# Filling the second layer's maxima phase with its key units, and pipelining the first layer's rounds, in a two-layer gated cross-attention kernel

## The chip, the cores and the metric

The kernel runs on all eight cores of one Trainium2 chip. Each core takes one of eight batch entries (100 queries of width 512, 722 context rows) and all the weights; no core talks to another. The metric is the device time in microseconds (us) of the slowest core. The weights are read from HBM by every core, in f32.

## The reference, cut to what matters

```python
x = x + tanh(g_xattn[0]) * attention0(layernorm(x), ctx)        # 16 heads of 32
x = x + tanh(g_ffn[0]) * ffn0(layernorm(x))                     # ternary weights, 8-bit activations
x = x + tanh(g_xattn[1]) * attention1(layernorm(x), ctx, ctx)   # temperature of each head from its scores
x = x + tanh(g_ffn[1]) * experts(layernorm(x))                  # 8 experts, 24 of 100 rows each
# ffn0: scale = 1 / clip(mean(abs(w)), 1e-5); w -> clip(round(w * scale), -1, 1) / scale
#       out = bitlinear(silu(bitlinear(x, w_gate)) * bitlinear(x, w_up), w_down)
# attention1: scores = Q K^T / sqrt(32)
#       mean_sim = scores.mean(), max_sim = scores.max(axis=-1).mean(), var(softmax(scores)).mean()
#       -> MLP with two gelu layers -> t;  attn = softmax(Q K^T / (2 t)) @ V
# experts: top 24 rows of each expert, h = silu(x Wg) * (x Wu), x_e = h Wd, weighted scatter back
```

## The kernel before, in words

The kernel has two stages. `trunk_stage` computes both attentions and the ternary feed-forward block; `mixture_stage` computes the experts. The expert weights are 96 pieces of 1 MiB (gate, up and down; four of each for each of eight experts). They go through a ring of 22 places of 1 MiB each, named by `MOE_SLOTS`. Seven places (0 to 6) are the ring's own and also carry the trunk's weights. Thirteen (7 to 19) lie over memory of the trunk: 7 to 9 over the first layer's keys and values (`KT0`, `VT0`), 10 to 14 over the split context and the value weights (`ctxT`, `W1`), 15 and 16 over the key weights (`W0`), 17 to 19 over the ternary weights. Two (20, 21) lie over scratch of the attention. All loads are issued by SyncE (SP) in one queue in written order; before each load it waits until the place is free (`released`). Trunk weights are loaded in the order of `PLAN`, where ("f", n) are the twelve pieces of the ternary block, ("w", n) the key and value weights of both layers, ("wq", n) and ("wo", n) the query and output weights.

A key or value projection is cut into 28 units of 12 matmuls (`unit`): 8 key units (362 or 360 columns) and 6 value units (512 columns) for each layer, named K0, V0, K1, V1 by their first number. A unit needs a PSUM bank, and its result is copied out by ScalarE (ACT): `keys_out`, `values_out`. Key units of layer 1 are counted in `k_act`.

Work of the trunk in order, after the keys of layer 0:

1. First maxima phase: for each of 16 heads TensorE (PE) makes scores (`first_score`), in pairs of heads with three sets of banks, and VectorE (DVE) takes their maximum. After each pair PE runs 11 matmuls of units (`fill`): value units of layer 0, then the first two key units of layer 1. DVE and ACT also work on the ternary weights here: `magnitude` (sum of absolute values of a piece), `round_piece` on DVE and `ternary` on ACT. The scale of a matrix needs all four magnitudes, then a sum over the partitions by a matmul (`sum_partitions`). A place of the ring is free when `ternary` is done with it.
2. Rounds of layer 0 (`Turned`): eight rounds, each with `scores` on PE, `exponentials` on ACT and `weigh` on PE. Every second round a group of four heads is divided on DVE (`divide`) and projected with the output weights (`project`). `scores(n)` waits for the exponentials of round n-1. The order on PE is scores(n), eight matmuls of key units K1+3 to K1+7, sometimes a projection, weigh(n). One value bank is used.
3. Residual, normalisation, ternary block with value units of layer 1 between, residual, normalisation, queries of layer 1.
4. Second maxima phase: 16 heads in four sets of banks; PE makes scores, DVE takes maxima and squares the exponentials of 11 heads, ACT makes exponentials and squares 5 heads. PE has no other work here.
5. A small MLP, the last value unit, and the rounds of layer 1, in the order scores(n), weigh(n-1) with two value banks.

Then `mixture_stage` picks rows and works through the pieces in a fixed order; each piece's place is loaded again when its matmuls are done (`w_used`).

## Time and profile before

| | us |
|---|---|
| median of 3 runs | 491.7 (491.35 to 493.17) |
| profiled execution, slowest core | 495.0 |
| its span, first to last instruction, core 3 | 493.1 |
| spans of the eight cores | 481.0 to 493.1 |
| PE, DVE, ACT busy | 402.4, 155.4, 153.6 |
| mean granted PE clock, core 3 | 0.81 |
| DMA bytes, mean rate over the span | 124.67 MB, 253 GB/s |

Times in the rows below are microseconds from the span's start on core 3. In a timeline row the first number is the start, the second the length, and "x" counts the instructions merged into it; a bracket gives the idle time before the row and what ended it. Pipelined matmuls overlap, so the start of the next row is a better end than start plus length. The clock is a share of full speed: 1.00 is 2.4 GHz and 0.50 is 1.2 GHz.

### The profile page before, as it was taken

Reading aid. Unit: us, or ns where it says so; the run is one execution under the profiler, and the core shown is the slowest. Engines: PE = TensorE matmul, PEld = TensorE weight load, DVE = VectorE, ACT = ScalarE, POOL = GpSimd, SP = SyncE. Lnnn points to the kernel's source line nnn. Section 1 sums busy time; section 2 is a strip of 40 time slices with the busy share of each in tenths; the row PEclk is TensorE's granted clock in tenths of the full one; section 3 lists DMA queues with packets and bytes.
Section 4 is the critical chain, followed back from the end, with each engine's and each line's share of the span. In section 5 each row is a group of like instructions: output and inputs, shape, how many; then the busy total and the mean of one; then the engine's idle time right before and its main releaser. Section 6 shows DMA issues by size and latency. Waiting matters only on the chain.

```text
span 493.1 us, 7521 instructions; the slowest of 8 cores (481.0 to 493.1 us)
## 1 busy us (share of the span) xinstructions
PE 402.4 (82%) x3189; PEld 241.0 (49%) x3189; DVE 155.4 (32%) x295; ACT 153.6 (31%) x248; POOL 7.6 (2%) x30
## 2 busy tenths in 40 slices
PE   2989998397688797875599999878779888779695
PEld 2975667285456453753455454434324324325261
DVE  2436687264672695213411212101000101000100
ACT  3374465266753385333121221110110101101100
POOL 1000000001001000002000000000000000000000
PEclk9999899799989755698589999977676576576756
DMA  7796362256399900860689999999999999999990
GB/s 186 233 337 235 102 223 106 86 169 178 137 300 332 374 13 1 259 256 23 237 242 313 344 337 341 342 337 345 323 340 330 343 344 334 350 330 336 335 341 21
DMA packets 19452, 124.67 MB, mean 253 GB/s; under 512 B 3084, under 2 KB 3220, under 8 KB 4700
## 3 DMA queue, kind: packets, MB, share of 16 engines
q1 hardware_dynamic: 19420, 124.20, 75.1%
q8 instruction: 25, 0.41, 0.3%
q14 instruction: 7, 0.06, 0.0%
HBM read 123.99 MB, written 0.20 MB: 252 GB/s over the span
## 4 chain that ended last, share of the span: by engine, by line
DMA 27%; PE 22%; DVE 1%; SPq 1%; ACT 1%; issue 0%
DMA ring<-in_moe_gate 27%; PE moe_gu L1144 8%; PE moe_fb L1167 8%; PE moe_rb L1144 2%; PE moe_yb L1144 1%; PE moe_ob L1182 1%; SPq L1380 1%; PE moe_gu L1128 1%; PE moe_fb L1136 0%; PE moe_yb L1116 0%; DVE work L1269 0%; PE moe_rb L1111 0%; ACT KT L1221 0%; DVE best L1268 0%; DVE x L1308 0%
## 5 line engine op out<-in xcount | busy, mean ns | idle before, releaser
L1144 PE MATMUL moe_gu<-ring,xe 128*32 128x512 f32 x512 | 84.9, 744 | 16.7 <-DMA ring<-in_moe_gate 14.1
L1167 PEld LDWEIGHTS moe_fb<-both,KT 128*128 128x128 f32 x512 | 75.3, 233 | 33.8 <-issue 31.9
L1291 DVE COPY KT<-moe_gu 128x512 f32<-128x512 f32 x32 | 22.1, 692 | 203.7 <-PE moe_gu L1144 203.7
L1167 PE MATMUL moe_fb<-both,KT 128*128 128x24 f32 x512 | 78.5, 305 | 0.4 <-ACT KT L1227 0.4
L1227 ACT COPY KT<-moe_gu 128x512 f32<-128x512 f32 x32 | 18.6, 586 | 114.1 <-PE moe_gu L1144 114.1
L489 PE MATMUL trunk_big<-w,ctxT 128*128 128x512 f32 (+1 forms) x144 | 42.3, 441 | 0.0
L1144 PEld LDWEIGHTS moe_gu<-ring,xe 128*32 128x32 f32 x512 | 13.1, 121 | 51.1 <-issue 48.2
L489 PEld LDWEIGHTS trunk_big<-w,ctxT 128*128 128x128 f32 (+1 forms) x144 | 27.2, 198 | 10.3 <-issue 4.5
L1144 PE MATMUL moe_rb<-ring,hT 128*32 128x512 f32 x128 | 23.5, 829 | 7.8 <-DMA ring<-in_moe_down 7.8
L249 ACT ACTIVATE work<-trunk_big 128x1200 f32<-128x1200 f32 x16 | 18.7, 1170 | 33.2 <-PE trunk_big L241 33.2
L1144 PE MATMUL moe_yb<-ring,hT 128*32 128x512 f32 x128 | 21.8, 760 | 7.2 <-DMA ring<-in_moe_down 7.2
L1233 ACT ACTIVATE sg<-moe_fb 128x96 f32<-128x96 f32 x32 | 8.0, 250 | 62.8 <-PE moe_fb L1167 62.8
L513 PE MATMUL trunk_big<-ctxT,w 128*128 128x362 f32 x96 | 18.8, 364 | 9.0 <-ACT ctxT L665 9.0
L699 ACT ACTIVATE tern<-ring,neg_round 128x2048 fp8e4<-128x2048 f32 x12 | 23.9, 1998 | 6.9 <-DVE ring L849 6.9
L513 PEld LDWEIGHTS trunk_big<-ctxT,w 128*128 128x128 f32 x96 | 18.6, 218 | 9.0 <-issue 9.0
L627 PE MATMUL trunk_big<-KT,QM 32*100 32x361 f32 x64 | 19.8, 712 | 2.8 <-ACT work L793 2.0
L274 DVE RECIPROCAL rden<-trunk_big 128x100 f32<-128x100 f32 x8 | 6.3, 783 | 41.0 <-PE trunk_big L266 41.0
L486 PE MATMUL trunk_big<-ctxT,w 128*128 128x362 f32 (+1 forms) x96 | 19.1, 340 | 0.0
L793 ACT ACTIVATE work<-trunk_big,tops 100x722 f32<-100x722 f32 x16 | 13.6, 855 | 12.3 <-DVE tops L985 12.3
L266 PE MATMUL trunk_big<-work,V 128*32 128x100 f32 (+1 forms) x384 | 12.9, 268 | 5.5 <-ACT work L249 4.1
L881 DVE TENSOR_REDUCE tops<-trunk_big 100x1 f32<-100x722 f32 x16 | 14.1, 905 | 10.5 <-PE trunk_big L536 10.3
L486 PEld LDWEIGHTS trunk_big<-ctxT,w 128*128 128x128 f32 x96 | 15.5, 188 | 2.0 <-issue 1.1
(192 smaller groups left out, 409.2 us busy)
## 6 DMA issues: line engine op xcount, KB each, us to landing
ring<-in_moe_gate SPq DMA_DIRECT2D x32, 1024.0 KB, 32.3
ring<-in_moe_up SPq DMA_DIRECT2D x32, 1024.0 KB, 32.4
ring<-in_moe_down SPq DMA_DIRECT2D x32, 1024.0 KB, 32.7
ring<-in_ffn SPq DMA_DIRECT2D x12, 1024.0 KB, 9.2
ring<-in_kv SPq DMA_DIRECT2D x3, 1024.0 KB, 17.8
ring<-in_wq SPq DMA_DIRECT2D x2, 1024.0 KB, 11.9
ring<-in_wo SPq DMA_DIRECT2D x2, 1024.0 KB, 12.0
ring<-in_ctx SPq DMA_DIRECT2D x4, 361.0 KB, 8.2
```

What stands on the lines that cost most here:

```text
L249: self.nc.scalar.activation(self.S.ET[:, n % 2].rearrange("p g t q -> p g (t q)"), self.banks[:, :, 0:CHUNKS * NQ], ACT.Exp).then_inc(self ...
L486: last = nc.tensor.matmul(bank[:, 0:cols.stop - cols.start], w[:, sw, i * D + o * P:i * D + (o + 1) * P], ctxT[:, sc, i, cols], start=star ...
L489: last = nc.tensor.matmul(bank[0:SIZES[g], :], ctxT[:, sc, i, g * P:g * P + SIZES[g]], w[:, sw, i * D:(i + 1) * D], start=start, stop=stop)
L513: last = nc.tensor.matmul(unit_bank(u)[:, 0:cols.stop - cols.start], W[0][:, sw, i * D + o * P:i * D + (o + 1) * P], ctxT[:, sc, i, cols], ...
L627: last = nc.tensor.matmul(head_banks(h)[0:NQ, half, 0:KHALF], S.QM[r:r + DH, c, 0, :], KT1[r:r + DH, c, half * KHALF:(half + 1) * KHALF], ...
L699: nc.scalar.activation(tern[:, n, k, :], piece("f", 4 * n + k), ACT.Sign, bias=S.neg_round[:], saturate=False).then_inc(tern_ready, 1)
L793: nc.scalar.activation(S.junk[0:NQ, n % NE_BUF, :].rearrange("p (s k) -> p s k", s=2), head_banks(n)[0:NQ, :, 0:KHALF], ACT.Exp, bias=S.to ...
L881: nc.vector.tensor_reduce(S.tops[0:NQ, h // HPC, h % HPC, 0:1].unsqueeze(2), bank[0:NQ, :, 0:KHALF], axis=AXY, op=ALU.max, negate=True).th ...
L1144: last = nc.tensor.matmul(bank[t * ST:(t + 1) * ST, :], operand(t), w[:, t * BANK:(t + 1) * BANK], start=start, stop=stop)
L1167: last = nc.tensor.matmul(fb[:, p % 2, at:at + CAP], parts[:, 2 * (p % 2) + k, t * P:(t + 1) * P], both[:], start=True, stop=True)
L1227: nc.scalar.copy(parts[:, 2 * (p % 2), :], gu[:, 2 * p % 3, :]).then_inc(gate_out, 1)
L1291: nc.vector.tensor_copy(parts[:, 2 * (p % 2) + 1, :], gu[:, (2 * p + 1) % 3, :]).then_inc(up_out, 1)
```

## The change

The value units of layer 0 alone fill the first maxima phase, 8 matmuls after each pair of heads instead of 11. Key units K1 and K1+1 run between that phase and the rounds of layer 0 (before: K1+2). The rounds of layer 0 have no fill; they take the order of layer 1's rounds, with two value banks (`rounds`). Units K1+2 to K1+7 move to the second maxima phase: after each pair of heads PE runs up to 14 of their matmuls, in banks 6 and 7, so the heads have three sets of banks instead of four. Heads 0, 4, 8 and 12 wait for the keys of their group to be copied out. ACT copies a unit out after the exponentials of head 1, 3, 5, 7, 9 and 11. ACT squares 4 heads, DVE 12.

The second ternary matrix gets its scale in the first maxima phase (head 12) instead of during the rounds, so more of its magnitudes and roundings move; the third gets it by a matmul in round 6. The split of value weights w2 moves to heads 13 and 15 on DVE. Places are ordered anew: the output weights wo0 go to place 2 (free after w2's split) and ahead of f10 and f11, which go to places 4 and 3 (free after ternary pieces 5 and 6). The feed-forward buffers move from places 15 and 16 to places 7 and 8; places 15 and 16 now hold key weights until the second maxima phase. Between the first attention and the end of the trunk the queue is: piece 1, wo1, pieces 2 to 5, after the ternary block 6 to 11, after the last unit 12 to 18 (before: 13 to 18).

```diff
-MOE_SLOTS = [6, 0, 1, *AFTER_FIRST, 2, 3, *AFTER_FFN, *AFTER_VALUES, 5, 4, *AFTER_SECOND]
+MOE_SLOTS = [6, 9, 0, 1, 4, 3, *(7, 8, 17, 18, 19), 5, *range(10, 17), 2, 20, 21]
...
-        ("f", 8, 0), ("f", 9, 1), ("f", 10, 2), ("wo", 0, 4), ("f", 11, 3), ("w", 3, 5)]
-LATER = [("wq", 1, 5), ("wo", 1, 4)]
+        ("f", 8, 0), ("f", 9, 1), ("wo", 0, 2), ("f", 10, 4), ("f", 11, 3), ("w", 3, 5)]
+LATER = [("wq", 1, 5), ("wo", 1, 2)]
...
+COMPLETED = [*range(K0, V0), *range(V0, K1), K1, K1 + 1, *range(V1, V1 + 5), *range(K1 + 2, V1), V1 + 5]
...
-        T0 = Turned(nc, S, m, "at0", 0, KT0, VT0, S.QM, big[:, 0:4, :], [big[:, 4, :]], y0, piece("wo", 0), arrived("wo", 0))
+        T0 = Turned(nc, S, m, "at0", 0, KT0, VT0, S.QM, big[:, 0:4, :], [big[:, 4, :], big[:, 5, :]], y0, piece("wo", 0), arrived("wo", 0))
...
-        SETS = NE_BUF = 4
-        SQUARES_ACT = [h for h in range(NH) if h % 3 == 2]
+        NE_BUF = 4
+        SQUARES_ACT = [h for h in range(NH) if h % 4 == 2]
...
-        SUM_HEAD, SUM_UNITS, SUM_AT = 4, {K1 + 3: 1, K1 + 7: 2}, 400
-        FILL_FROM, FILL_TO, FILL = V0 + 1, K1 + 2, 11
-        ROUND_FROM, ROUND_FILL = K1 + 3, 8
-        ACT_PIECES = {0: (0, 1, 2), 1: (0, 1), 2: (0,)}
+        SUM_HEADS, SUM_AT, SUM_ROUND = {4: 0, 12: 1}, 400, 6
+        VALUE_FILL, KEY_FILL, SETS = 8, 7, 3
+        ACT_PIECES = {0: 3, 1: 3, 2: 2}
...
+                at, end = (V0 + 1) * UNIT_MM, K1 * UNIT_MM
                 for p in range(NH // 2):
                     first_score(2 * p)
                     first_score(2 * p + 1)
-                    fill(at, min(end, at + FILL))
-                    at = min(end, at + FILL)
+                    fill(at, min(end, at + VALUE_FILL))
+                    at = min(end, at + VALUE_FILL)
...
-                unit(K1 + 2)
+                unit(K1)
+                unit(K1 + 1)
                 pe.wait_ge(v_act, KC)
-                for n in range(DC * ROUNDS):
-                    T0.scores(pe, n)
-                    at = ROUND_FROM * UNIT_MM + n * ROUND_FILL
-                    fill(at, min(V1 * UNIT_MM, at + ROUND_FILL))
-                    if n >= ROUNDS and n % ROUNDS == 0:
-                        T0.project(pe, n // ROUNDS - 1)
-                    T0.weigh(pe, n)
-                unit(V1, 0, UNIT_MM // 2)
-                T0.project(pe, DC - 1)
+                def rounds(T, before_last):
+                    for n in range(DC * ROUNDS + 1):
+                        if n < DC * ROUNDS:
+                            T.scores(pe, n)
+                        if n >= 1:
+                            T.weigh(pe, n - 1)
+                        if n >= ROUNDS + 2 and n % ROUNDS == 0:
+                            T.project(pe, n // ROUNDS - 2)
...
+                        if T is T0 and n == SUM_ROUND:
+                            pe.wait_ge(*unit_left(K1))
+                            sum_partitions(2, unit_bank(K1)).then_inc(sum_mm, 1)
+                    before_last()
+                    T.project(pe, DC - 1)
+                def start_of_values():
+                    pe.wait_ge(sum_out, 1)
+                    unit(V1, 0, UNIT_MM // 2)
...
+                at, end = (K1 + 2) * UNIT_MM, V1 * UNIT_MM
                 for h in range(NH):
...
-                    if h == 3:
-                        pe.wait_ge(*unit_left(V1 + 4))
+                    if h % HPC == 0:
+                        pe.wait_ge(*unit_left(K1 + 2 * c + 1))
                     if h >= SETS:
                         pe.wait_ge(first_exp, h - SETS + 1)
...
+                    if h % 2 == 1:
+                        fill(at, min(end, at + 2 * KEY_FILL))
+                        at = min(end, at + 2 * KEY_FILL)
...
+                for n in range(DC * ROUNDS):
+                    T0.exponentials(act, n)
+                    if n < 4:
+                        ternary(1, n)
+                    elif n == 4:
+                        magnitude(2, 1)
                     elif n == 5:
                         w_high_halves(3)
...
                     if n in SQUARES_ACT:
                         square(n)
+                    for u in range(K1 + 2, V1):
+                        if ((u - K1 - 1) * UNIT_MM - 1) // (2 * KEY_FILL) * 2 + 1 == n:
+                            keys_out(u)
...
                     if h == 3:
                         magnitude(0, 3)
-                    if h in (5, 7, 9, 11):
-                        round_piece(0, (h - 5) // 2)
-                    if h == 8:
-                        w_rest_half(2, 0)
-                    if h == 10:
-                        w_rest_half(2, 1)
+                    if h in (5, 7, 8, 10):
+                        round_piece(0, (5, 7, 8, 10).index(h))
+                    if h == 11:
+                        magnitude(1, 3)
+                    if h in (13, 15):
+                        w_rest_half(2, (h - 13) // 2)
...
-                    if h == 2:
+                    if h == 13:
```

## Rows read from the trace of the kernel before

**Rows 1.** Page, clock granted to PE in 40 slices of 12.3 us, in tenths
```profile
PEclk9999899799989755698589999977676576576756
```
**Rows 2.** Busy times by stretch: us, PE, PEld, DVE, ACT, POOL, clock, DMA share, GB/s
```profile
247.00:485.00 238.00, 206.61 (x1290) 100.12 (x1286) 27.37 (x64) 31.46 (x72) 0.00 (x0) 0.77 0.97 327
```
**Rows 3.** Timeline of the DMA issues on SP: output weights, first reloaded expert place
```profile
88.79 0.33 SPq L392 DMA_DIRECT2D ring<-in_wo  x1
...
247.05 0.33 SPq L1380 DMA_DIRECT2D ring<-in_moe_gate  x1
```
**Rows 4.** Timeline of PE, first maxima phase to the first round
```profile
42.85 2.83 PE L489 MATMUL trunk_big<-w,ctxT 128*128 128x512 f32 x11
...
48.88 4.37 PE L489 MATMUL trunk_big<-w,ctxT 128*128 128x512 f32 x11
53.18 1.47 PE L536 MATMUL trunk_big<-KT,QM 32*100 32x361 f32 x8
...
72.55 2.24 PE L486 MATMUL trunk_big<-ctxT,w 128*128 128x362 f32 x12
74.72 0.41 PE L235 MATMUL trunk_big<-top_parts,ones_r 32*128 32x300 f32 x4
74.96 0.82 PE L241 MATMUL trunk_big<-QM,KT 32*128 32x100 f32 x24
```
**Rows 5.** Timeline of DVE, first maxima phase
```profile
44.59 2.27 DVE L830 TENSOR_REDUCE abs_part<-ring 128x1 f32<-128x2048 f32 x1
...
49.81 1.28 DVE L849 TENSOR_SCALAR ring<-ring,w_scale 128x2048 f32<-128x2048 f32 x1
54.67 1.73 DVE L881 TENSOR_REDUCE tops<-trunk_big 100x1 f32<-100x722 f32 x2 [3.58 <-PE trunk_big L536]
...
59.63 1.22 DVE L816 TENSOR_TENSOR w<-ring,w 128x1024 fp32r<-128x1024 f32 x1
...
71.81 0.18 DVE L891 COPY tops<-tops 100x16 f32<-100x16 f32 x1
```
**Rows 6.** Timeline of PE, rounds of layer 0: first projection, a weigh, last projection
```profile
93.87 2.00 PE L283 MATMUL trunk_big<-ring,xn 128*100 128x512 f32 x2 [7.80 <-DMA ring<-in_wo]
...
99.93 0.72 PE L266 MATMUL trunk_big<-work,V 128*32 128x100 f32 x24
...
121.50 1.10 PE L283 MATMUL trunk_big<-ring,xn 128*100 128x512 f32 x2
```
**Rows 7.** Timeline of ACT in a round of layer 0: exponentials, then a ternary piece
```profile
98.55 1.17 ACT L249 ACTIVATE work<-trunk_big 128x1200 f32<-128x1200 f32 x1 [9.79 <-PE trunk_big L241]
99.62 1.99 ACT L699 ACTIVATE tern<-ring,neg_round 128x2048 fp8e4<-128x2048 f32 x1
```
**Rows 8.** Timeline of DVE, normalisation after the first attention
```profile
125.80 0.17 DVE L151 RECIPROCAL norm_small<-norm_small 100x1 f32<-100x1 f32 x1 [0.85 <-ACT norm_small L147]
```
**Rows 9.** Timeline of PE: second maxima phase begins, ends; first round of layer 1
```profile
163.58 1.50 PE L627 MATMUL trunk_big<-KT,QM 32*100 32x361 f32 x16 [0.67 <-DVE QM L201]
...
188.72 0.90 PE L216 MATMUL trunk_big<-ident,tops 100*128 100x100 f32 x4 [3.25 <-ACT work L793]
...
198.35 1.48 PE L241 MATMUL trunk_big<-QMs,KT 32*128 32x100 f32 x24
```
**Rows 10.** Timeline of DVE and ACT: a square, exponentials, a square, a key unit's copy
```profile
175.03 0.89 DVE L976 CUSTOM_DVE_ANT_0 work<-work 100x722 f32<-100x722 f32 x1
...
166.09 0.86 ACT L793 ACTIVATE work<-trunk_big,tops 100x722 f32<-100x722 f32 x1 [8.74 <-DVE tops L985]
...
168.76 0.81 ACT L787 ACTIVATE work<-work 100x722 f32<-100x722 f32 x1
...
81.85 0.56 ACT L682 ACTIVATE KT<-trunk_big,cols 128x360 f32<-128x360 f32 x1
```
**Rows 11.** One score matmul: first phase, second phase from 168.6 (ns min/median/max)
```profile
L536 PE MATMUL trunk_big<-KT,QM x64: 459/462/543, 37.3 to 69.6; 32*100 32x361 f32 x64
...
L627 PE MATMUL trunk_big<-KT,QM x43: 535/803/918, 168.3 to 184.7; 32*100 32x361 f32 x43
```

More of the change, by code:

```diff
@@ L75 @@
 FIRST_KEYS_ACT, FIRST_KEYS_DVE = (0, 6, 2, 4), (1, 7, 3, 5)
+COMPLETED = [*range(K0, V0), *range(V0, K1), K1, K1 + 1, *range(V1, V1 + 5), *range(K1 + 2, V1), V1 + 5]
+DONE = {u: n + 1 for n, u in enumerate(COMPLETED)}
+UNIT_BANK = {**{u: u for u in range(V0)}, **{u: 6 + u % 2 for u in range(V0, K1)}, K1: 7, K1 + 1: 6, V1: 7, V1 + 1: 4, V1 + 2: 7, V1 + 3: 6, V1 + 4: 7,
+             **{u: 6 + u % 2 for u in range(K1 + 2, V1)}, V1 + 5: 6}
+SAME_BANK = {u: [v for v in COMPLETED[:n] if UNIT_BANK[v] == UNIT_BANK[u]] for n, u in enumerate(COMPLETED)}
 class Mem:
@@ L308, in trunk_stage @@
         first_sets = [big[:, 2 * k:2 * k + 2, :] for k in range(3)]
[L309 removed]
+        tops0, y0 = big[:, 5, :], big[:, 6, :]
         def piece(kind, n):
@@ L348, in unit_bank @@
         def unit_bank(u):
-            return big[:, u if u < V0 else 6 + u % 2, :]
+            return big[:, UNIT_BANK[u], :]
         def unit_left(u):
@@ L360, in trunk_stage @@
                     ("wq", 0): (Q.q_mm, 1), ("wq", 1): (Q.q_mm, 2), ("wo", 0): (T0.y_mm, 1), **{("f", n): (tern_ready, n + 1) for n in range(12)}}
-        SUM_HEAD, SUM_UNITS, SUM_AT = 4, {K1 + 3: 1, K1 + 7: 2}, 400
-        FILL_FROM, FILL_TO, FILL = V0 + 1, K1 + 2, 11
-        ROUND_FROM, ROUND_FILL = K1 + 3, 8
-        ACT_PIECES = {0: (0, 1, 2), 1: (0, 1), 2: (0,)}
-        def completed(first, per_step, step):
-            return [u for u in range(first, V1) if ((u - first + 1) * UNIT_MM - 1) // per_step == step]
+        SUM_HEADS, SUM_AT, SUM_ROUND = {4: 0, 12: 1}, 400, 6
+        sum_mm = sem("sum_mm")
+        VALUE_FILL, KEY_FILL, SETS = 8, 7, 3
+        ACT_PIECES = {0: 3, 1: 3, 2: 2}
         MEAN = 1.0 / (INNER * D)
@@ L474, in unit @@
                     if first == 0:
-                        pe.wait_ge(*unit_left(u - 2))
+                        if SAME_BANK[u]:
+                            pe.wait_ge(*unit_left(SAME_BANK[u][-1]))
                     bank = unit_bank(u)
@@ L491, in unit @@
                     if end == UNIT_MM:
-                        if u in SUM_UNITS:
-                            last = sum_partitions(SUM_UNITS[u], bank)
                         last.then_inc(kv_mm, 1)
@@ L536, in first_score @@
                         last = nc.tensor.matmul(bank[0:NQ, half, 0:KHALF], S.QM[r:r + DH, c, 0, :], KT0[r:r + DH, c, half * KHALF:(half + 1) * KHALF], start=True, stop=True)
-                    if h == SUM_HEAD:
-                        last = sum_partitions(0, bank[:, 0, :])
+                    if h in SUM_HEADS:
+                        last = sum_partitions(SUM_HEADS[h], bank[:, 0, :])
                     last.then_inc(score0_mm, 1)
@@ L575, in _ @@
                 pe.wait_ge(xq_ready, 1)
+                pe.wait_ge(*unit_left(V1 + 1))
                 for c in range(DC):
@@ L648, in _ @@
                 pe.wait_ge(v_act, 2 * KC)
-                for n in range(DC * ROUNDS + 1):
-                    if n < DC * ROUNDS:
-                        T1.scores(pe, n)
-                    if n >= 1:
-                        T1.weigh(pe, n - 1)
-                    if n >= ROUNDS + 2 and n % ROUNDS == 0:
-                        T1.project(pe, n // ROUNDS - 2)
-                T1.project(pe, DC - 1)
+                rounds(T1, lambda: None)
             @block.scalar
@@ L726, in _ @@
                 ternary(0, 0)
+                ternary(0, 1)
                 values_out(V0 + 3)
-                ternary(0, 1)
+                magnitude(1, 1)
+                ternary(0, 2)
                 values_out(V0 + 4)
-                ternary(0, 2)
-                magnitude(1, 1)
+                magnitude(1, 2)
+                ternary(0, 3)
+                w_high_halves(2)
                 values_out(V0 + 5)
-                ternary(0, 3)
+                magnitude(2, 0)
                 keys_out(K1)
                 keys_out(K1 + 1)
-                keys_out(K1 + 2)
-                magnitude(2, 0)
-                def between_rounds(n):
-                    if n in (2, 3, 4):
-                        ternary(1, n - 2)
+                for n in range(DC * ROUNDS):
[4 more added lines that the diff above has]
+                        magnitude(2, 1)
                     elif n == 5:
                         w_high_halves(3)
-                    elif n == 6:
-                        ternary(1, 3)
-                for n in range(DC * ROUNDS):
-                    T0.exponentials(act, n)
-                    for u in completed(ROUND_FROM, ROUND_FILL, n):
-                        keys_out(u)
-                    between_rounds(n)
                 table_of(ACT.Sqrt)
@@ L832, in sum_pieces @@
                 def sum_pieces(n):
-                    on_act = sum(len(ACT_PIECES[k]) for k in range(n + 1))
+                    on_act = sum(ACT_PIECES[k] for k in range(n + 1))
                     dve.wait_ge(abs_act, on_act)
@@ L1332, in flamingo @@
         sb.at = over + 8 * 4 * PIECE
-        ffn = Place(nc, sb.at, sb.at + 16 * PIECE // 2)
+        ffn = Place(nc, over, over + 2 * 4 * PIECE)
         W0 = sb("w0", [P, 2, PIECE], F32R)
```

71 lines of the change are left out of this document (30 added, 41 removed).

## The prediction

> **What bounds the kernel now.** I first read the busy times by stretch for the experts' part [rows 2]: from 247 to 485 us the DMA engines are 97% busy at 327 GB/s, so the second half is a pure stream of weights. The timeline of SP [rows 3] says when that stream can start: the first place of the ring is loaded again at 247.05, when PE has used a piece. By then all 22 places are full, whatever the trunk did, and 96 - 22 = 74 pieces remain: 74 x 1.0486 MB / 327 GB/s = 237 us, to 484, and the tail brings the span to 493.1. So the end is the trunk's end plus a constant, and one microsecond of trunk is one microsecond of the result. The change leaves 22 places, and the last places still come free in time: 7 pieces after the last unit need 7 x 3.2 = 22 us, and rounds and row selection after it take about 48 (from 197 to 245). I cost the new order of places at nothing; if pieces came late, PE would wait for them, but it needs the 22 pieces over some 36 us, so the cover is wide.
>
> The trunk is a chain of stages with different limits, read from the timelines of the engines. In the first maxima phase PE is in turn with DVE [rows 4, 5]. In the rounds of layer 0 PE waits 7.80 us for the output weights, issued at 88.79 and there at 93.87 [rows 3, 6], so a lone MiB takes 5.1 us. In the second maxima phase DVE is the limit, 16 x (0.83 maximum) + 11 x (0.83 square) and PE has scores only [rows 9, 10]; the granted clock is 0.7, 0.5, 0.5 of full over it [rows 1].
>
> **Sum 1: first maxima phase and what stands before the rounds.** PE does 8 value matmuls (0.25 each, from x11 in 2.75) after each pair of heads (1.4), 3.4 us for a pair instead of 4.15 [rows 4]. That looks like 6 us less, but two things eat it. At head 4 both kernels wait for the first matrix's sum; there the clock fell and 11 matmuls took 4.37 instead of 2.83 [rows 4]. After it, pairs at 3.4 bring PE to head 12 at 62. Head 12 now waits for the second matrix's sum. Its last magnitude is of piece f7, which is loaded into f1's place when `ternary(0, 1)` is done: two maxima, a rounding at about 56.1, ternary done 58.1, the load 5.1 (above) 63.3, the magnitude 2.27 [rows 5] 65.6, two small steps 66.3. Then head 13 1.4, fill 2.0, last pair 1.5 to 71.2, two maxima 1.7, and the split of w2 (1.22 [rows 5]), which now stands on DVE ahead of the copy of the maxima: 74.1, where it was 71.81. Then a second key unit of 2.17 (72.55 to 74.72) in PE's way. Scores of round 0 start at 79.3 instead of 74.72: **+4.6 us**. PE has 4 to 6 us with almost no dense matmul at head 12, and after the shorter pause at head 4 the clock fell; if it falls, head 13 and the fill cost another 2 (bounds 0 and 3.5).
>
> The Trainium skill ("DMA: Bandwidth & Descriptors", Measured) gives 6.15 us for a load of 1 MB where the row has 5.1; by it the wait at head 12 would be one microsecond longer.
>
> **Sum 2: rounds of layer 0.** Before: from 74.72 to the reciprocal of the next normalisation at 125.80 [rows 4, 8], 51.1 us. The stall for the output weights goes (place 2 is free after w2's split at 74, so wo0 lands by 80, ten us before its first projection). With two value banks and no fill, PE needs 2.3 us a round (scores 1.05, weigh twice 24 matmuls 1.25 [rows 6]) and half a projection of 1.0. What is late next is ACT: exponentials (1.07 to the next start) and a ternary piece, magnitude or split half pair (1.9): 2.98 a round [rows 7]. Six rounds of it, 17.9 us, begin 1.1 after the first scores; the seventh exponentials end at 20.1, the sum's matmul stands ahead of the last scores on PE, the eighth exponentials end at 23.2, then the last weigh 1.3, a projection 1.0, half a value unit 1.5, the last projection 1.1 [rows 6], residual and statistics 2.3: 30.4 us. The loads that feed it follow ACT: f10, f11, w3 are issued after `ternary(1, 0..2)`, 3 us apart, and each lands 5 us later, 3 us ahead of use. DVE's roundings and magnitudes (1.2 and 2.27) fit into 2.98 a round. **-20.7 us** (bounds -17, if PE drops to the low clock there or a load is late by one round, and -22).
>
> **Sum 3: ternary block, second residual, queries.** The same instructions in the same order, with value units at the same places: 0 (bounds -1 and +1). The waits added for banks (`unit_left(V1 + 1)`) stand behind a copy that ACT makes 0.5 us before it is needed. Queued behind them on PE is the ternary block, so a late copy would show at once.
>
> **Sum 4: second maxima phase.** Before, 163.58 to 188.72 [rows 9]: 25.1 us. The fill itself is cheap: 72 key matmuls of 0.181 (2.17 for 12 [rows 4]), 13 us in a phase where PE has time. What costs is that head 4, 8 and 12 wait for key units that ACT copies only after the exponentials of head 3, 7, 11. So the pipeline runs empty every four heads. For one group, from its first scores: pair 1.40, 14 key matmuls 2.53, so the second pair starts at 3.93; DVE takes the first maximum 1.49 later (53.18 to 54.67 [rows 4, 5]), then a square 0.83, the second maximum 0.83; exponentials of head 3 start 0.95 to 1.1 after that, the copy of the unit starts 0.85 later and takes 0.65 with its accumulator (0.56 in [rows 10]). 3.93 + 1.49 + 0.83 + 0.83 + 1.07 + 0.85 + 0.65 = 9.7 us for four heads, which took 5.8 at DVE's pace. Three groups 29.1; the last one has no fill and ends with head 15's exponentials 8.9 later: 38.0. **+12.9 us**. ACT's extra load (6 copies, 3.9, less a square) is inside this chain and not beside it; DVE's extra square is hidden in the new gaps.
>
> The clock again: between the fill of one group and the first of the next PE has 3.2 us of one pair of scores and a wait. Before it fell in the rows PE had done just that: scores, a wait and scores from 45.6 to 48.9, and its fill took 4.37. At the low level a score matmul is 803 ns, not 462 [rows 11], a pair about 2.6 us, and a fill of 14 up to 5.1. I take a drop in four of five pauses, with 2.2 us each for two groups and 1 us for heads 12 to 15: **+4** (bounds 0 and 15).
>
> The Trainium skill ("TensorE: Matmul & The Clock Gate", HAM oscillation) says that gaps in the matmul work make PE fall to the half clock and that the return is paid after every gap. By it every pause counts and the +4 is rather 5. The rows agree at head 4.
>
> **Sum 5: MLP, rounds of layer 1, experts.** Unchanged in order and work: 0. The last 13 us of the second maxima phase are without fill as before, so I expect the low clock of slices 15 and 16 [rows 1] again.
>
> Total: 4.6 - 20.7 + 12.9 = -3.2 with a full clock, and +2 +4 for the clock: **+2.8 us**. The sum was made in the profiled execution (span 493.1, 495.0 with what lies around it), which would become 497.8. It is 3.3 above the median of the runs; the trunk's stages have the same lengths in both, so I carry the difference: 491.7 + 2.8 = 494.5 us.
>
> **The rivals.**
> 1. *The forecast, clock drops in the pauses*: 494.5, between 492 and 498. For it: the drop after head 4. Chance 0.42.
> 2. *The clock holds* (other side, faster). The pauses hold pairs of scores and the fill around them is dense; slice 10 and 17 stood at 0.9 or more through short waits [rows 1]. It decides at the fill after heads 1, 5 and 9: 2.6 us each, not 4 to 5. Then -3.2: 488.5. Chance 0.22.
> 3. *It comes out even*: half of the drops, or the head-12 wait shorter by an earlier f7. -0.5: 491.2. Chance 0.21.
> 4. *The low clock stays on through the second maxima phase*, as it did before for scores alone. Then a group takes 2.6 + 5.1 + 5.8 + 1.1 = 14.6 instead of 9.7: -3.2 + 2 + 14.7 = 13.5, 505. Against it: 14 dense matmuls stand in each half of a group, and with 11 after a pair the clock came back. Chance 0.08.
> 5. *The fill keeps the clock up beyond the phase*. Then three rounds of layer 1 cost 1.2 less each for PE (scores 0.82, not 1.48 [rows 4, 9]), and the last value unit 2: -3.2 - 5.5 = -8.7, 483. Against it: nothing is filled after head 11. Chance 0.07. The change failing to do what it says has little room: the fill is written out, only its waits can undo it.
>
> **How the numbers follow.** The likeliest is 494.5. Cases 2 and 3 must be in the range, 4 and 5 are the left-out tails: 487 to 500. The likeliest's own range is 492 to 498. A measurement can tell about 0.5%, 2.5 us, from no change. Slower by more: case 4 and most of 1, 0.42. Within: 3 and the rest of 1, 0.33. Faster: 2 and 5 with a little lost to the border, 0.25.
>
> **What would show each step.** Scores of round 0 start 4 to 7 us later than 74.72, with PE waiting at `sum_partitions` of head 12. No wait for wo at the first projection; exponentials of layer 0 about 3.0 apart. In the second maxima phase waits of PE for ACT's key copies before heads 4, 8, 12, with DVE idle for some 2.5 us each, and a length of 38 to 44 us from first scores to the transposes of the maxima (25.1 before). Fills of 14 key matmuls of 2.6 us (clock holds) or 4 and more. The first reload of an expert place at 247 + 3, and the same 237 us behind it. I am wrong if heads 4, 8 and 12 don't wait, if the rounds of layer 0 take more than 34 us, or if the expert stream doesn't move with the trunk's end.

## The result, and the profile after

The changed kernel takes 500.49 us (median of 4 runs, 498.73 to 502.69); the kernel before took 492.25 beside it (491.35 to 493.17). The ratio is 1.0167, interval 1.0127 to 1.0207: **8.2 us slower**. The forecast was 494.5, slower by 2.8, with a range that ended at 500. So the direction was right, the size was not, and the time lies just outside. The profiled execution took 500.75 us; its slowest core is now core 1, with a span of 498.9. In some executions the cores of one die have a lower granted clock (0.71 to 0.78, the others about 0.81) and need some per cent more time: medians and ratios here leave such executions out, but the profiled one of e1_fill24 is of this kind, and cores at 0.76 to 0.78 are in two of the three left of e2_keys_early and in all of e4_sum14, so that of these two only the stages are compared.

All eight cores run the same program, so I cut each core's PE timeline at the same instructions and took the median over the cores. Every row is one profiled execution (us); "stalls" is the sum of PE's idle times of 0.9 us or more that the trace puts to "issue", from the first scores to the experts.

| kernel | first maxima phase | rounds 0 | block, queries | second maxima phase | rounds 1 | experts | stalls |
|---|---|---|---|---|---|---|---|
| before | 37.4 | 53.9 | 34.7 | 25.2 | 35.6 | 242.2 | 2.3 |
| changed | 45.6 | 35.9 | 34.9 | 42.0 | 37.0 | 239.6 | 4.5 |
| forecast of the difference | +6.6 | -20.7 | 0 | +16.9 | 0 | 0 | |
| measured difference | +8.2 | -18.0 | +0.2 | +16.8 | +1.4 | -2.6 | +2.2 |

The first maxima phase ends here where the first round's scores start, so it has the key units that stand ahead of them; the MLP took 9.23 in both. The trunk's stages give 8.2 - 18.0 + 0.2 + 16.8 + 1.4 = +8.6 us, and the timed runs say +8.2. The -2.6 of the experts is the execution of before: its 242.2 is alone, and the other kernels of this study have 238.5 to 241.5. That can also be why it was 3.3 above the median of its runs.

Below are the rows that answer to those of before. Busy times of core 1 by stretch, columns as in [rows 2]:

```profile
255.00:493.00 238.00, 207.55 (x1300) 96.66 (x1292) 27.38 (x64) 32.04 (x73) 0.00 (x0) 0.77 0.96 327
```

SP's queue on core 1 [rows 3]:

```profile
76.67 0.33 SPq L395 DMA_DIRECT2D ring<-in_wo  x1
...
255.74 0.33 SPq L1380 DMA_DIRECT2D ring<-in_moe_gate  x1
```

The experts are the same stream at 327 GB/s, and it starts 8.7 us later (247.05 before). PE on core 1 in the first maxima phase, up to the first round [rows 4]:

```profile
47.18 3.78 PE L492 MATMUL trunk_big<-w,ctxT 128*128 128x512 f32 x8
...
61.80 1.45 PE L537 MATMUL trunk_big<-KT,QM 32*100 32x361 f32 x4
65.44 0.38 PE L500 MATMUL trunk_big<-abs_sum,ones 128*128 128x1 f32 x2 [2.19 <-DVE abs_sum L843]
65.76 2.72 PE L537 MATMUL trunk_big<-KT,QM 32*100 32x361 f32 x4
68.41 3.71 PE L492 MATMUL trunk_big<-w,ctxT 128*82 128x512 f32 x8
...
77.28 4.24 PE L489 MATMUL trunk_big<-ctxT,w 128*128 128x362 f32 x24
81.45 0.41 PE L243 MATMUL trunk_big<-top_parts,ones_r 32*128 32x300 f32 x4
```

PE waits 2.19 us behind the scores of head 12 for the sum, head 13 after it takes 2.72 where one head alone takes 1.45, and the 8 matmuls 3.71 instead of 2.1. The clock fell like this after head 12 on all eight cores. After head 4 (the row at 47.18) it fell on five of them and held on three. DVE beside it [rows 5]:

```profile
61.87 0.90 DVE L883 TENSOR_REDUCE tops<-trunk_big 100x1 f32<-100x722 f32 x1
62.84 2.29 DVE L837 TENSOR_REDUCE abs_part<-ring 128x1 f32<-128x2048 f32 x1
65.23 0.16 DVE L843 TENSOR_REDUCE abs_sum<-abs_part 128x1 f32<-128x4 f32 x1
...
75.42 1.22 DVE L823 TENSOR_TENSOR w<-ring,w 128x1024 fp32r<-128x1024 f32 x1
76.56 0.18 DVE L893 COPY tops<-tops 100x16 f32<-100x16 f32 x1
```

On core 1, and on core 3, DVE goes from a maximum to the magnitude at once: the load f7, issued at 57.95, is there before DVE asks for it. On the other six cores DVE waits 0.3 to 1.3 us for it, as on core 0:

```profile
60.28 2.29 DVE L837 TENSOR_REDUCE abs_part<-ring 128x1 f32<-128x2048 f32 x1 [1.12 <-DMA ring<-in_ffn]
```

ACT on core 1 in the rounds of layer 0 [rows 7]:

```profile
82.58 1.17 ACT L257 ACTIVATE work<-trunk_big 128x1200 f32<-128x1200 f32 x1 [0.38 <-PE trunk_big L249]
83.65 1.99 ACT L708 ACTIVATE tern<-ring,neg_round 128x2048 fp8e4<-128x2048 f32 x1
85.55 1.16 ACT L257 ACTIVATE work<-trunk_big 128x1200 f32<-128x1200 f32 x1
...
97.32 1.19 ACT L257 ACTIVATE work<-trunk_big 128x1200 f32<-128x1200 f32 x1
...
101.34 1.17 ACT L257 ACTIVATE work<-trunk_big 128x1200 f32<-128x1200 f32 x1 [0.96 <-PE trunk_big L249]
104.61 1.17 ACT L257 ACTIVATE work<-trunk_big 128x1200 f32<-128x1200 f32 x1 [2.10 <-PE trunk_big L249]
```

The first six exponentials start (97.32 - 82.58)/5 = 2.95 us apart. Then ACT waits for PE, and PE waits for no other engine and no load of weights [rows 6]:

```profile
94.92 1.10 PE L291 MATMUL trunk_big<-ring,xn 128*100 128x512 f32 x2
...
100.57 0.70 PE L249 MATMUL trunk_big<-QM,KT 32*128 32x100 f32 x16 [1.31 <-issue]
...
106.59 0.59 PE L274 MATMUL trunk_big<-work,ones 128*32 128x100 f32 x17 [1.25 <-issue]
...
224.68 0.72 PE L274 MATMUL trunk_big<-work,V 128*32 128x100 f32 x24 [2.63 <-issue]
```

The first projection (94.92) has no wait, where there were 7.80 us. The two "issue" stalls at 100.57 and 106.59 are new: no core had one of 0.9 us or more in these rounds before. The last row is in the rounds of layer 1, which had them before as well.

PE in the second maxima phase [rows 9], first core 1:

```profile
152.83 1.47 PE L643 MATMUL trunk_big<-KT,QM 32*100 32x361 f32 x8 [0.67 <-DVE QM L209]
...
162.49 1.47 PE L643 MATMUL trunk_big<-KT,QM 32*100 32x361 f32 x8 [1.78 <-ACT KT L691]
163.89 3.90 PE L489 MATMUL trunk_big<-ctxT,w 128*128 128x362 f32 x14
...
173.67 1.51 PE L643 MATMUL trunk_big<-KT,QM 32*100 32x361 f32 x8 [1.78 <-ACT KT L691]
175.11 4.05 PE L489 MATMUL trunk_big<-ctxT,w 128*128 128x362 f32 x14
...
184.84 2.45 PE L643 MATMUL trunk_big<-KT,QM 32*100 32x361 f32 x12 [3.76 <-ACT KT L691]
```

and the same on core 0, one of two cores (0 and 7) on which the clock held:

```profile
151.36 1.47 PE L643 MATMUL trunk_big<-KT,QM 32*100 32x361 f32 x8 [0.67 <-DVE QM L209]
...
161.03 1.47 PE L643 MATMUL trunk_big<-KT,QM 32*100 32x361 f32 x8 [1.79 <-ACT KT L691]
162.42 2.58 PE L489 MATMUL trunk_big<-ctxT,w 128*128 128x362 f32 x14
...
170.69 1.47 PE L643 MATMUL trunk_big<-KT,QM 32*100 32x361 f32 x8 [1.77 <-ACT KT L691]
...
180.36 2.60 PE L643 MATMUL trunk_big<-KT,QM 32*100 32x361 f32 x12 [3.77 <-ACT KT L691]
```

Every fourth head waits for ACT's key copy (the two rows at 162.49 and 173.67), which stands behind exponentials that wait for DVE's maxima. A group of four heads takes 161.03 - 151.36 = 9.67 us at full clock and 173.67 - 162.49 = 11.18 where the clock fell (the fill 3.90 instead of 2.58).

### The profile page after: what moved, and what is told of

The parts are those of the page before. It is cut to its first block, busy times and chain, and to the rows that moved or that the text cites. A ratio compares the mean times of both kernels' runs of the same rounds, so it can differ in the third digit from the quotient of the medians.

```text
span 498.9 us, 7524 instructions; the slowest of 8 cores (484.2 to 498.9 us)
## 1 busy us (share of the span) xinstructions
PE 405.9 (81%) x3189; PEld 239.0 (48%) x3189; DVE 152.5 (31%) x295; ACT 155.8 (31%) x248; POOL 7.6 (2%) x30
## 4 chain that ended last, share of the span: by engine, by line
DMA 34%; PE 15%; DVE 1%; issue 0%; ACT 0%
DMA ring<-in_moe_gate 20%; DMA ring<-in_moe_down 13%; PE moe_fb L1167 6%; PE moe_gu L1144 5%; PE moe_yb L1144 1%; PE moe_rb L1144 1%; PE moe_ob L1182 1%; DMA gwT<-in_gate_w 1%; PE moe_gu L1128 1%; PE moe_yb L1116 0%; DVE work L1269 0%; PE moe_fb L1136 0%; ACT KT L1221 0%; DVE best L1268 0%; DVE x L1308 0%
## 5 line engine op out<-in xcount | busy, mean ns | idle before, releaser
L1167 PEld LDWEIGHTS moe_fb<-both,KT 128*128 128x128 f32 x512 | 72.6, 226 | 33.5 <-issue 31.5
L1167 PE MATMUL moe_fb<-both,KT 128*128 128x24 f32 x512 | 75.8, 299 | 0.5 <-ACT KT L1227 0.5
L492 PE MATMUL trunk_big<-w,ctxT 128*128 128x512 f32 (+1 forms) x144 | 44.8, 458 | 0.0
L492 PEld LDWEIGHTS trunk_big<-w,ctxT 128*128 128x128 f32 (+1 forms) x144 | 27.9, 203 | 12.9 <-issue 8.0
L514 PEld LDWEIGHTS trunk_big<-ctxT,w 128*128 128x128 f32 x96 | 18.6, 219 | 8.4 <-issue 8.4
L643 PE MATMUL trunk_big<-KT,QM 32*100 32x361 f32 x64 | 14.2, 561 | 9.9 <-ACT KT L691 7.3
L489 PE MATMUL trunk_big<-ctxT,w 128*128 128x362 f32 (+1 forms) x96 | 20.5, 372 | 0.0
L489 PEld LDWEIGHTS trunk_big<-ctxT,w 128*128 128x128 f32 x96 | 18.3, 217 | 3.2 <-issue 3.2
L985 DVE TENSOR_REDUCE tops<-trunk_big 100x1 f32<-100x722 f32 x16 | 14.2, 906 | 17.1 <-PE trunk_big L643 17.1
L883 DVE TENSOR_REDUCE tops<-trunk_big 100x1 f32<-100x722 f32 x16 | 14.2, 906 | 13.6 <-PE trunk_big L537 13.5
L537 PE MATMUL trunk_big<-KT,QM 32*100 32x361 f32 x64 | 17.6, 546 | 0.8 <-DVE QM L209 0.8
```

What stands on the lines that cost most here:

```text
L489: last = nc.tensor.matmul(bank[:, 0:cols.stop - cols.start], w[:, sw, i * D + o * P:i * D + (o + 1) * P], ctxT[:, sc, i, cols], start=star ...
L492: last = nc.tensor.matmul(bank[0:SIZES[g], :], ctxT[:, sc, i, g * P:g * P + SIZES[g]], w[:, sw, i * D:(i + 1) * D], start=start, stop=stop)
L514: last = nc.tensor.matmul(unit_bank(u)[:, 0:cols.stop - cols.start], W[0][:, sw, i * D + o * P:i * D + (o + 1) * P], ctxT[:, sc, i, cols], ...
L537: last = nc.tensor.matmul(bank[0:NQ, half, 0:KHALF], S.QM[r:r + DH, c, 0, :], KT0[r:r + DH, c, half * KHALF:(half + 1) * KHALF], start=Tru ...
L643: last = nc.tensor.matmul(head_banks(h)[0:NQ, half, 0:KHALF], S.QM[r:r + DH, c, 0, :], KT1[r:r + DH, c, half * KHALF:(half + 1) * KHALF], ...
L883: nc.vector.tensor_reduce(S.tops[0:NQ, h // HPC, h % HPC, 0:1].unsqueeze(2), bank[0:NQ, :, 0:KHALF], axis=AXY, op=ALU.max, negate=True).th ...
```

## The experiments

Ratios are to the kernel before on the same chip, with a 95% interval. The stages are cut as above.

| kernel | first maxima | rounds 0 | second maxima | rounds 1 | experts | stalls | median us (before beside it) | ratio |
|---|---|---|---|---|---|---|---|---|
| changed, again (e6) | 46.5 | 36.2 | 42.0 | 36.3 | 240.4 | 5.3 | 501.83 (493.08) | 1.0201 [1.0125, 1.0277] |
| e1_fill24 | 47.3 | 36.2 | 36.1 | 36.4 | 239.6 | 4.7 | 496.38 (491.87) | 1.0065 [1.0024, 1.0106] |
| e2_keys_early | 60.0 | 39.2 | 28.1 | 37.2 | 239.4 | 6.1 | 502.09 (491.87) | 1.0215 [1.012, 1.031] |
| e4_sum14 | 45.7 | 37.0 | 42.0 | 36.8 | 238.5 | 6.0 | 505.57 (491.87) | 1.0280 [1.0212, 1.0348] |
| e7_sum_in_rounds | 41.8 | 39.5 | 42.3 | 36.8 | 241.5 | 5.3 | 501.95 (493.08) | 1.0201 [1.0162, 1.0239] |
| e8_sum_fill24 | 41.8 | 41.2 | 35.9 | 36.1 | 240.3 | 4.2 | 494.92 (493.08) | 1.0039 [1.0004, 1.0074] |
| e5_quiet | 46.3 | 34.8 | 39.2 | 35.0 | 239.6 | 1.3 | 517.84 (493.08) | |
| e3_before_wo | 37.4 | 44.4 | 25.2 | 37.0 | 239.1 | 2.7 | 480.19 (491.87) | 0.9758 [0.9676, 0.984] |
| e9_wo_again | 36.7 | 45.4 | 25.2 | 35.7 | 239.2 | 2.1 | 481.23 (491.24) | 0.9791 [0.9743, 0.9839] |

**e6_changed_again: the changed kernel on another chip,** as the partner of e5, e7 and e8.

> The changed kernel unchanged, on the same chip and in the same rounds as the three beside it, as their base: 499 to 502 us, or 1.0167 of before.

It repeats the result (1.0201, within the first interval).

**e1_fill24: does the pipeline drain because a group's keys are finished too late?**

```diff
-VALUE_FILL, KEY_FILL, SETS = 8, 7, 3
+VALUE_FILL, KEY_FILL, SETS = 8, 12, 3
```

> One number is changed in the changed kernel: 24 key matmuls after each of the first three pairs of heads of the second maxima phase instead of 14 after five pairs. The work is the same, 72 matmuls; both key units of a group of heads are then copied out after the first pair of the group before. Theory A (the pipeline drains at heads 4, 8 and 12 because the copy stands behind the exponentials of heads 3, 7 and 11): three pairs at 1.4 + 4.3 = 5.7 us, then ten heads at DVE's pace, 17.2 + 1.5 + 16 = 34 to 36 us for the phase instead of 42.0, PE has no wait for ACT's key copies, time 6 to 8 us shorter. Theory B (the phase is long because of the fill itself and the low clock): 41 to 43 us, time unchanged.

With 24 matmuls after each pair both units of a group are done one to three pairs of heads earlier than before; their work is the same. The second maxima phase fell from 42.0 to 36.1, and the ratio to the kernel before from 1.0167 (1.0201 in e6) to 1.0065: 5 to 7 us, where 6 to 8 were expected. PE on core 0:

```profile
149.84 1.47 PE L643 MATMUL trunk_big<-KT,QM 32*100 32x361 f32 x8 [0.67 <-DVE QM L209]
151.24 4.25 PE L489 MATMUL trunk_big<-ctxT,w 128*128 128x362 f32 x24
155.42 1.47 PE L643 MATMUL trunk_big<-KT,QM 32*100 32x361 f32 x8
...
166.58 1.48 PE L643 MATMUL trunk_big<-KT,QM 32*100 32x361 f32 x12
```

No wait for key copies is left, and PE runs dense for 17 us. So the drain was the cost, 5.9 us of it. Of the 10.9 that remain over 25.2, e2 below puts 2.4 to 2.9 on what is left without any fill; the rest is PE's own fill, which is now ahead of the heads.

**e2_keys_early: all six key units ahead of the rounds.**

```diff
-                unit(K1)
-                unit(K1 + 1)
+                for u in range(K1, V1):
+                    unit(u)
...
-                    if h % 2 == 1:
-                        fill(at, min(end, at + 2 * KEY_FILL))
-                        at = min(end, at + 2 * KEY_FILL)
```

> The changed kernel with key units K1+2 to K1+7 also run between the first maxima phase and the rounds of layer 0, nothing in the second maxima phase. Theory A (fill and its waits are the whole growth of the second maxima phase): the phase is back at 25 to 26 us from 42.0, the first maxima stretch grows by 6 x 2.17 = 13.0 us, the sum is -3.8 us. Theory B (three sets of banks, and 12 instead of 11 squares on DVE, are a part of it): the phase stays over 28 us and the sum is zero or positive. If the low clock in the second phase costs the rounds of layer 1 nothing, these stay at 37.0.

A miss for theory A. The first maxima phase grew by 14.4 over the changed kernel, as 72 matmuls must (13.0), but the second came down only to 28.1 (27.6 on the four cores with the higher clock), not to 25.2, without any fill. What is left of the change there is three sets of banks and twelve squares on DVE. The one square more is 0.83 us of the 2.4; the two were not tried apart. And the rounds of layer 0 grew by 3.3: the issue stalls in them are 2.1 to 5.4 us on a core (median 4.1), where the changed kernel has 1.1 to 2.6 (median 1.9). PE on core 3:

```profile
111.70 0.53 PE L274 MATMUL trunk_big<-work,ones 128*32 128x100 f32 x16
116.79 0.56 PE L274 MATMUL trunk_big<-work,ones 82*32 82x100 f32 x8 [4.56 <-issue]
117.28 2.03 PE L291 MATMUL trunk_big<-ring,xn 128*100 128x512 f32 x2
```

PE stands 4.56 us in the middle of one `weigh`, and the projection after it takes 2.03, not 1.10: the clock fell as well.

**e4_sum14: is the pause at head 12 only the place of the wait?**

```diff
-        SUM_HEADS, SUM_AT, SUM_ROUND = {4: 0, 12: 1}, 400, 6
+        SUM_HEADS, SUM_AT, SUM_ROUND = {4: 0, 14: 1}, 400, 6
```

> The changed kernel with the sum of the second matrix at head 14 instead of head 12. Theory A (PE waits at head 12 for piece f7's magnitude, and the clock falls in that pause): the wait of 2.2 us goes, fills after head 11 are at full clock, the first maxima stretch is 4 to 6 us shorter (45.6 to 40 to 41.5), so is the time. Theory B (DVE's magnitude ahead of maximum 12 sets the end, whatever PE does): 0 to -1.5 us.

Theory A missed: the stage is unchanged (45.7). PE on core 3:

```profile
68.15 0.38 PE L500 MATMUL trunk_big<-abs_sum,ones 128*128 128x1 f32 x2 [2.14 <-DVE abs_sum L843]
68.46 2.67 PE L537 MATMUL trunk_big<-KT,QM 32*100 32x361 f32 x4
...
74.19 6.27 PE L489 MATMUL trunk_big<-ctxT,w 128*128 128x362 f32 x24
```

The pause has moved with its head, since DVE reaches the sum two maxima and a split later as well, and the low clock now falls on the two key units (6.27 instead of 4.24). One core is not like the others: on core 1 the stage took 42.0, on the other seven 45.1 to 46.9. It is the only one of them on which the clock held after head 4.

**e7_sum_in_rounds: the second matrix's sum back in the rounds,** as before the change.

```diff
-        SUM_HEADS, SUM_AT, SUM_ROUND = {4: 0, 12: 1}, 400, 6
+        SUM_HEADS, SUM_AT, SUM_ROUNDS = {4: 0}, 400, {1: 1, 7: 2}
...
-                    if n < 4:
-                        ternary(1, n)
+                    if 1 <= n < 5:
+                        ternary(1, n - 1)
```

> The changed kernel with the scale of the second ternary matrix moved back into the rounds of layer 0: its last magnitude in round 0, its sum by a matmul in round 1, all roundings and ternary pieces one round later, the third matrix's sum in round 7. Theory A (the head-12 sum makes PE and DVE wait for each other for some 4 us and drops PE's clock behind it): first maxima stretch from 45.6 to 39 to 41 us, rounds of layer 0 1 to 3 us longer, time 2 to 5 us shorter than the changed kernel. Theory B (head 12 was cover for other waits; the stretch is bound by DVE's total): stretch 43 to 45, time equal.

The first maxima phase gives back 4.7 us against e6 (46.5 to 41.8), so that much of its growth was the sum at head 12. But the rounds take 3.3 of it (36.2 to 39.5) and the time is the same. ACT on core 1:

```profile
82.01 2.00 ACT L708 ACTIVATE tern<-ring,neg_round 128x2048 fp8e4<-128x2048 f32 x1 [2.00 <-DVE ring L852]
83.92 1.15 ACT L257 ACTIVATE work<-trunk_big 128x1200 f32<-128x1200 f32 x1
```

ACT, the bound of these rounds, waits 2.00 us (on all eight cores) for a rounding that DVE can only start after the sum. The other 1.3 us is not traced to a cause; two cores have an issue stall of 4.55 and 5.51 us there.

**e8_sum_fill24: both edits together.**

```diff
-VALUE_FILL, KEY_FILL, SETS = 8, 7, 3
+VALUE_FILL, KEY_FILL, SETS = 8, 12, 3
```

(on top of e7)

> The one before with 24 key matmuls after each of the first three pairs of the second maxima phase as well. If the two causes are separate they add: second maxima phase 36, first 39 to 41, time 8 to 11 us under the changed kernel, so 490 us or a little under before. If they share a cause the gain is no more than the larger of the two.

6.9 us better than e6 on the same chip, less than the 8 to 11 expected, and still no faster than before. The gain is e1's (second maxima phase 35.9); e7's part is again given back (rounds of layer 0 41.2).

**e5_quiet: do the "issue" stalls come with the weight loads?** Expert piece 0 and wq1 are issued only after the rounds of layer 0, pieces 12 to 18 only after the rounds of layer 1, so DMA is quiet there. The held-back loads delay the queries and the experts (the row selection takes 27.8 instead of 12.2), so its total time says nothing.

```diff
-                expert_pieces(0, 1)
-                load("wq", 1)
-
                 sp.wait_ge(T0.pv_mm, DC * ROUNDS)
                 sp.wait_ge(Q.bias_added, 1)
+                expert_pieces(0, 1)
+                load("wq", 1)
...
                 sp.wait_ge(kv_mm, NUNITS)
+                sp.wait_ge(T1.y_mm, 1)
```

> The changed kernel with the loads of expert pieces kept out of the two stretches of rounds: piece 0 and the query weights wait for the last weigh of layer 0, pieces 12 to 18 wait for the last projection of layer 1. For a look at the stalls of PE that the profile puts to 'issue' (its next instructions are not there), 4.5 us a core in the changed kernel's rounds, 2.3 before. Theory A (the instructions come over the same DMA engines, behind 1 MiB loads of weights): in the rounds of layer 1 no stall over 1 us, the stretch 37.0 falls to 34 to 35 us; in layer 0 those after w3's load go. Theory B (PE simply uses up its instructions faster than they can come): stalls of the same length at the same instructions, stretch 36 to 37.5 us. The time itself is not what this run is for: the held-back loads make the experts start with fewer full places.

Busy times of core 1 in the rounds of layer 1 of the changed kernel, columns as in [rows 2]:

```profile
205.00:235.00 30.00, 24.44 (x602) 19.27 (x598) 4.92 (x11) 10.85 (x10) 0.00 (x0) 0.82 0.73 247
```

and of e5:

```profile
205.00:235.00 30.00, 24.87 (x616) 19.04 (x616) 7.38 (x16) 10.92 (x11) 0.00 (x0) 0.84 0.02 3
```

With the DMA share at 0.02 instead of 0.73, no core has a stall of 0.9 us in these rounds; the stage takes 35.0 instead of 36.3 in e6 on the same chip (37.0 in the first execution of the changed kernel, 35.6 before). In the rounds of layer 0, where f10, f11 and w3 still load, seven cores keep one stall and core 5 has only 0.22 us. Core 3 has it at the very instruction of 100.57 above:

```profile
97.87 0.70 PE L249 MATMUL trunk_big<-QM,KT 32*128 32x100 f32 x16 [1.21 <-issue]
```

So the stalls sit at fixed instructions of PE, and go where loads are quiet. On what PE waits there can be read from the DMA packets in the same traces. The page lists a queue for instructions beside the weights' queue (packets, MB, share):

```profile
q8 instruction: 25, 0.41, 0.3%
```

That is 16 KiB a packet. The profiled executions of all eleven kernels hold 181 stalls of 0.9 us or more in the two stretches of rounds. All stand at six places of PE's list of matmuls and weight loads, numbers 1211, 1467, 1723, 3003, 3259 and 3515, which lie whole multiples of 256 apart. And every one ends 0.9 to 1.7 us (median 1.4) after a packet of q8 has landed, where a random moment of these rounds does so in 9 of 100 cases. On core 1 of the changed kernel the packets land at 99.09, 105.20, 215.80 and 223.29, and PE goes on at 100.57, 106.59, 217.20 and 224.68. So PE waits for its next block of 256 instructions. Why the block comes late beside loads of weights is not shown: the trace has no time at which it was asked for.

**e3_before_wo and e9_wo_again: the kernel before, with the output weights' place and turn alone.** No unit, round or sum is moved.

```diff
-        ("f", 8, 0), ("f", 9, 1), ("f", 10, 2), ("wo", 0, 4), ("f", 11, 3), ("w", 3, 5)]
-LATER = [("wq", 1, 5), ("wo", 1, 4)]
+        ("f", 8, 0), ("f", 9, 1), ("wo", 0, 2), ("f", 10, 4), ("f", 11, 3), ("w", 3, 5)]
+LATER = [("wq", 1, 5), ("wo", 1, 2)]
...
-MOE_SLOTS = [6, 0, 1, *AFTER_FIRST, 2, 3, *AFTER_FFN, *AFTER_VALUES, 5, 4, *AFTER_SECOND]
+MOE_SLOTS = [6, 0, 1, *AFTER_FIRST, 4, 3, *AFTER_FFN, *AFTER_VALUES, 5, 2, *AFTER_SECOND]
```

> The kernel before with the order of places for wo0 alone: wo0 goes into place 2, free after the split of w2, ahead of f10 and f11, which go to places 4 and 3; the expert pieces follow the swap. Theory A (the 7.8 us stall at the first projection is on the path, the experts' stream moves with the trunk's end): no DMA wait at the projection, rounds of layer 0 46 us instead of 53.9, time 7 to 8 us shorter than before. Theory B (the stall hid something else, as the late f10 now that its place waits for a ternary piece): 0 to -3 us.

> The kernel before with the output weights' place and order alone (as e3_before_wo), timed in more rounds. Theory A (the lone wait for wo0, 7.80 us in row 93.87, was a real cost of the trunk, and one microsecond of trunk is one microsecond of the result): rounds of layer 0 44 to 45 us instead of 53.9, all other trunk stages as before, 481 to 484 us, ratio 0.975 to 0.985. Theory B (the gain of e3_before_wo was partly a lucky chip: the wait goes, but the time goes back to the experts' stream): rounds 44, but 487 to 490 us, ratio 0.99 or more.

Both say the same: 480.2 and 481.2 us, ratios 0.9758 and 0.9791. PE on core 3 of e3_before_wo, the first projection and the weigh after it:

```profile
88.75 1.02 PE L283 MATMUL trunk_big<-ring,xn 128*100 128x512 f32 x2
89.70 0.72 PE L266 MATMUL trunk_big<-work,V 128*32 128x100 f32 x24
```

The wait of 7.80 us is gone, and so is what followed it: the projection takes 1.02, not 2.00 [rows 6]. The rounds fell by 8.5 to 9.5 us, the trunk's stages of e9 together by 9.0, its time by 10.0. **This kernel beats both**: 10.0 (e9) and 11.7 us (e3) under the kernel before on the same two chips, and some 19 under the changed kernel (500.5, on another chip).

## Why the prediction missed

**The step that failed** is the price of PE's own time. Sum 2 put the time in which PE gets no instruction at nothing, without a reason; it is 1.1 to 2.6 us a core (median 1.9) in these rounds, most of the 2.7 that the sum is off. Sum 1 gave the low clock behind head 12 2 us; on the slowest core it cost 3.1, and the sum of the second matrix came 1.1 late.

**The frame held.** The stream of 238 us at 327 GB/s stands behind the trunk as before, the new order of places cost nothing (no trunk stage waits for a place, and the experts take no longer), and a microsecond of trunk is one of the result: +8.6 against +8.2, and -9.0 against -10.0 in e9. So was the step from the profiled execution to the median of the runs: the forecast's trunk of +2.8 on 491.7 missed by 6.0, and the terms alone are off by 1.6 + 2.7 + 0.2 - 0.1 + 1.4 = 5.8.

**Sum 1, first maxima phase: +8.2, not +4.6 + 2.** The mechanism was right and two sizes were off. On six cores the magnitude of f7 waits for its load, as the step said: it starts 24.5 to 27.0 us after the first scores (step: 63.3 - 37.3 = 26.0), and lies 5.2 to 6.1 us behind the issue of the load (step: 5.1). On the two slowest cores, 1 and 3, it was DVE that came late. There the clock had fallen after head 4 too: head 5, its fill and the next pair take 2.38 + 3.78 + 2.04 = 8.2 on core 1 and 5.0 on core 0, where it held. So the sum's matmul comes 65.44 - 35.38 = 30.1 after the first scores on core 1, and the step had 66.3 - 37.3 = 29.0. The second size is the clock's term of 2: behind head 12 the one head costs 2.72 - 1.45 = 1.3 more on core 1, the fill 3.71 - 2.1 = 1.6 and the last pair 0.2, some 3.1 us. Where the prediction names an end as a time of core 3 (scores of round 0 at 81.3 with the clock's term) and core 1 had 81.45, that is luck: core 1 had started 1.9 us earlier. Two key units took 4.24 in all, as counted.

The step also said that PE waits at head 4 in the kernel before, and that the clock fell there. These are head 4 and the sum behind it on core 3 of that trace:

```profile
45.60 1.45 PE L536 MATMUL trunk_big<-KT,QM 32*100 32x361 f32 x4
47.18 0.38 PE L499 MATMUL trunk_big<-abs_sum,ones 128*128 128x1 f32 x2
```

PE is idle for 0.13 us between them. The clock fell all the same, on six cores of that execution, and held on two (the stage 35.9 instead of 37.4).

**Sum 2, rounds of layer 0: -18.0, not -20.7.** The mechanism was right: no wait for wo0, exponentials 2.95 us apart against a forecast of 2.98. Core 1 needs 113.79 - 81.45 = 32.3 us from the first scores to the reciprocal of the next normalisation, where the step had 30.4, and its two stalls are 1.31 + 1.25 = 2.6. This term was missing: the step costs every instruction of the rounds and none of the time in which PE gets no instruction, though the rounds of layer 1 had such stalls of 1.3 to 2.4 us in the trace of before. Nor did I see that the term would come here. The DMA share on core 1 is 0.70 from 82 to 110 us, where before it was 0.31 from 75 to 110 on core 3. Busy loads alone don't do it: e3 and e9 have no such row in these rounds on any core, at a DMA share of 0.71 from 84 to 110 us on core 3 of e3. They still have eight key matmuls in each round, and the changed kernel has none: its rounds are short matmuls only, as those of layer 1 always were. Both together, busy loads and rounds without longer matmuls, is what the rows with stalls have in common; no run took this condition apart further.

A second point of this step only e3 and e9 could show: of the 18 us, 8.5 to 9.5 are the output weights' place. Two banks, the new order and the fill taken out bring the other 9.5 (45.4 to 35.9 against e9). In exchange the first maxima phase pays 8.9 (4.7 of it for the sum at head 12, by e7) and the second 16.8.

**Sum 3, block and queries: 0, measured +0.2.**

**Sum 4, second maxima phase: +16.9, measured +16.8.** The group of 9.7 us is in the rows as 9.67, and the cause is shown by e1. That the total fits to 0.1 us is luck, as two errors of one microsecond cancel: at full clock the phase took 39.06 on core 0, +13.9 instead of +12.9, since the last group is 10.1 and not 8.9; and with two drops 41.9 on core 1, +2.9 instead of +4. A drop costs 11.18 - 9.67 = 1.5 us, not 2.2. I expected a drop in four of five pauses; six cores of eight had two, two had none.

The Trainium skill ("TensorE: Matmul & The Clock Gate", HAM oscillation) describes a kernel in which every gap between groups of matmuls drops the clock, and the return is paid each time. Here the same pause of 1.8 us, ahead of the same instructions, left the fill at 2.58 on core 0 and brought it to 3.90 on core 1. So not every pause of this kernel pays, and the 5 us that the prediction made of that section would have been too much.

**Sum 5, MLP, rounds of layer 1, experts: 0, measured +1.4.** That this is the change's doing is not shown. Kernels whose rounds of layer 1 are those of before have 35.6, 37.0 (e3) and 35.7 (e9), and the changed kernel has 37.0 and 36.3 (e6): one execution differs from the next as much. What the step lacked is a term for the stalls, which e5 puts at 1.3 us of this stage against e6. They are 1.3 to 2.4 us long before and 0.9 to 3.2 in the changed kernel.

**Of the rivals,** the forecast's own mechanism is in the rows (waits ahead of heads 4, 8 and 12, drops on most cores), but 500.5 lies above its 492 to 498, and the case of 505 is not it: the clock comes back within each group (11.18 us, not 14.6). "The clock holds" was true of the second maxima phase on two cores only, and the slowest core decides. Even on these two the phase took 39.1, and the clock fell behind head 12. (Of the two slices that this rival names, 17 stood at 0.9 only if slices are counted from 0; counted as slices 15 and 16 are in Sum 5 it is 0.6.)

## What to carry to other kernels

When a change mixes a freed transfer with moved compute, price them apart. Here the edit that lets a late weight load start earlier was worth 10 to 12 us. Moving key units into "idle" PE time, and a sum into a pipeline of PE and DVE, cost 25.7 us in the two maxima phases and gave 9.5 in the rounds. Idle time of an engine in a pipeline of three is not free if the next step of the pipeline must wait for what fills it. Finish filling work a whole group ahead (e1), or not at all.

A sum over rows has no term for time in which an engine waits for its own instructions. Look for "issue" idle in the stages of before, and add it where the change makes another stage like them: here short matmuls without fill beside busy loads.
